# Attention beside a feed-forward gate: queries from raw x, one variance for two layer norms, and TensorE's order in periods of three chunks

**Profiler page.** The page is one execution under the profiler, slowest core; times in us unless marked ns, Lnnn a source line. Parts: engine busy times, 40 slices in busy tenths (PEclk is TensorE's granted clock), DMA queues, the critical chain, the costliest instruction groups (busy, mean ns, idle before and its releaser), DMA issues.

```text
span 174.2 us, 3285 instructions; the slowest of 8 cores (171.3 to 174.2 us)
## 1 busy us (share of the span) xinstructions
PE 156.9 (90%) x993; PEld 62.1 (36%) x993; DVE 85.0 (49%) x201; ACT 142.3 (82%) x145; POOL 39.3 (23%) x52
## 2 busy tenths in 40 slices
PE   5978889998799989999999999999999899888770
PEld 5957323332323322433332234333232233222160
DVE  1776617687843795244444942235667126200070
ACT  3033899778869999899999999899999999999700
POOL 4020000345670312144433130000100005840000
PEclk9996999999999999999999999999999999999997
DMA  5895000017999999990000000000000000030001
GB/s 113 215 326 197 4 0 0 0 39 136 120 125 111 117 131 110 112 98 2 0 0 4 0 2 2 0 4 0 0 4 0 0 0 0 6 90 0 0 9 38
DMA packets 9591, 9.21 MB, mean 53 GB/s; under 512 B 1121, under 2 KB 8802, under 8 KB 9314
## 3 DMA queue, kind: packets, MB, share of 16 engines
q1 hardware_dynamic: 9570, 8.94, 34.0%
HBM read 3.70 MB, written 0.52 MB: 24 GB/s over the span
## 4 chain that ended last, share of the span: by engine, by line
PE 64%; issue 12%; ACT 10%; DVE 10%; POOL 0%; DVEq 0%; ACTq 0%; POOLq 0%
PE accs L1091 24%; PE scores L1051 16%; ACT ring L518 10%; PE accs L1033 6%; PE accs L1043 6%; PE accs L928 4%; PE accs L1008 2%; PE accs L1107 1%; PE scores L928 1%; DVE own_diag L606 1%; PE accs L938 1%; DVE ln_rstd L580 1%; DVE ln_tmp L575 1%; DVE w_top L782 1%; DVE hn L585 1%
## 5 line engine op out<-in xcount | busy, mean ns | idle before, releaser
L518 ACT ACTIVATE ring<-scores,shift 128x1024 f32<-128x1024 f32 x128 | 133.4, 1128 | 10.3 <-PE scores L1051 9.5
L1091 PE MATMUL accs<-ring,values 128*32 128x512 f32 x512 | 68.2, 604 | 5.9 <-ACT ring L518 5.3
L1051 PE MATMUL scores<-queries,keys 64*128 64x512 f32 x256 | 47.6, 449 | 0.0
L1051 PEld LDWEIGHTS scores<-queries,keys 64*128 64x128 f32 x256 | 19.6, 186 | 52.7 <-issue 52.7
L710 DVE SCALAR_TENSOR_TENSOR u<-accs,s_quarter,u 128x512 f32<-128x512 f32 x16 | 12.0, 751 | 20.5 <-PE accs L1043 20.5
L1091 PEld LDWEIGHTS accs<-ring,values 128*32 128x32 f32 x512 | 10.5, 107 | 28.7 <-issue 28.4
L443 POOL TENSOR_SCALAR y_hi<-xn 128x512 fp32r<-128x512 f32 x8 | 4.9, 618 | 36.9 <-DVE xn L691 36.9
L682 DVE SCALAR_TENSOR_TENSOR y_pre<-accs,cols,y_pre 128x512 f32<-128x512 f32 x8 | 6.0, 750 | 12.0 <-PE accs L1033 12.0
L732 DVE STREAM_TRANSPOSE acc_T<-accs 128x256 f32<-128x256 f32 x8 | 3.1, 428 | 17.4 <-PE accs L1091 17.4
L445 POOL TENSOR_TENSOR y_lo<-xn,y_hi 128x512 fp32r<-128x512 f32 x8 | 10.4, 1298 | 1.2
L928 PE MATMUL accs<-ident 128*128 128x128 f32 x46 | 8.5, 364 | 1.9 <-POOL ident L393 1.9
(11 more groups left out here) (107 smaller groups left out, 125.7 us busy)
## 6 DMA issues: line engine op xcount, KB each, us to landing
w_int<-fc_q SPq DMA_DIRECT2D x2, 1024.0 KB, 9.5
keys<-q_hi SPq DMA_DIRECT2D x12, 128.0 KB, 6.7
keys<-q_lo SPq DMA_DIRECT2D x12, 128.0 KB, 7.9
queries<-q_hi SPq DMA_DIRECT2D x12, 64.0 KB, 6.6
queries<-q_lo SPq DMA_DIRECT2D x12, 64.0 KB, 7.9
x_in<-x_rows SPq DMA_DIRECT2D x4, 128.0 KB, 3.5
xT<-x_cols SPq DMA_DIRECT2D x1, 512.0 KB, 12.3
out_cols<-res SPq DMA_DIRECT2D x4, 128.0 KB, 1.8
```

Source lines behind the costliest of these rows:

```text
L518: act.activation(ring[:, n % RING, :], score_ps[n % SCORE_SLOTS], ACT.Exp, bias=0.0 if again else shift[:, g:g + 1], scale=SCALE).then_inc ...
L1051: mm = pe.matmul(target[:, b * QT:(b + 1) * QT], keys[half, g, c, :], queries[half, g, 4 * h:4 * h + 4, :].rearrange("p c n -> p (c n)"), ...
L1091: mm = pe.matmul(acc_ps[g % 2][q * VW:(q + 1) * VW, :], values[:, g, c, :], ring[:, (2 * t + q // 2) % RING, q % 2 * QT:(q % 2 + 1) * QT], ...
```

**Old kernel.**

| What | Value |
|---|---|
| times of three runs, us | 175.7, 191.46, 192.09 (median 191.46) |
| profiled execution, us | 175.83 |
| its span (slowest core 6), us | 174.2; the cores 171.3 to 174.2 |
| granted clock, mean of a core | 0.983 to 0.994 |
| PE (TensorE) busy | 156.9 us, 90% of the span |
| ACT (ScalarE) busy | 142.3 us, 82%: 128 exponentials of scores 133.4, eight tanh 5.1, two gate exponentials 1.3, the opening the rest |
| DVE (VectorE) busy | 85.0 us, 49% |
| POOL (GpSimd) busy | 39.3 us, 23% |
| chain that ended last | PE 64%, issue 12%, ACT 10%, DVE 10% |

**Task.**

```python
def _layernorm(x, eps=1e-5):                 # over the last axis
    return (x - mean(x)) / sqrt(var(x) + eps)

x  = L0_attn_x                               # (2, 2048, 256), float32
xn = _layernorm(x)
# attention: 16 heads over rows of reshape(HEADS, b, s, 16); q, k and v are the same
q  = einsum('bse,oe->bso', xn, wq) + bq
qh = kh = vh = q.reshape(16, b, s, 16)
attn = softmax(einsum('hbqd,hbkd->hbqk', qh, kh) / sqrt(256))
s  = einsum('bse,oe->bso', einsum('hbqk,hbkd->hbqd', attn, vh).reshape(b, s, 256), wu) + bu
# feed-forward on the same xn, with a second layer norm
h  = (xn - mean(xn)) * rsqrt(var(xn) + 1e-5) * gamma + beta
z  = silu(h @ dequant(fc1) + b1) @ dequant(fc2) + b2      # 256 -> 1024 -> 256
g  = silu(xn + 0.5 * z)
out = x + s * g
```

**Modification.** In the opening, q is multiplied from raw x (a transposed copy that is loaded, over ScalarE's queue, beside x) and only then corrected by the rows' mean and scale: minus the column sums of wq times the mean is added, then the row is scaled and bq added. Group 0's keys are spread and turned in quarters, the first in the opening and three as side units. The second layer norm takes its scale from the first one's variance, and GpSimd writes both normalised forms from x. The side units are renumbered (42 instead of 41 beside the three projections), and TensorE's order comes in periods of three chunks with three side units in periods 2 to 10 and two in the others. Three halves are scored ahead at the start instead of two.

```diff
-WARM = (34, 6, 6, 18)
-HIDDEN_STEPS = 6
-REST_STEPS = 10
+WARM = (14, 12, 18)
+REST_STEPS = (9, 7, 9)
 RING = 6
...
+KEYS0, TURN_Q, TURN_H, TURN_X, TOP, FC1, FC2 = 0, 3, 5, 7, 9, 10, 10 + EH * FC
 SIDE = FC2 + EH * FC
 PROJECT_FROM = 4
-FIRST_SIDE = 2
+FIRST_SIDE = 0
+FULL_PERIODS = range(2, 11)
 def pe_order():
-    steps = [(range(0, 2), False, range(0), False)]
-    for t in range(CHUNKS):
-        steps.append((range(min(2 * t + 2, HALVES), min(2 * t + 4, HALVES)), True, range(t, t + 1), False))
+    steps, half, t = [(range(0, SCORE_SLOTS), False, range(0), False)], SCORE_SLOTS, 0
+    for period in range(-(-CHUNKS // 3)):
+        full = period in FULL_PERIODS
+        for halves, before, chunks, behind in ((2, full, 1, True), (3, full, 2, False), (1, False, 0, not full)):
+            steps.append((range(half, min(half + halves, HALVES)), before, range(t, min(t + chunks, CHUNKS)), behind))
+            half, t = steps[-1][0].stop, steps[-1][2].stop
     return steps
...
-        query_bank = [bank[4], acc_ps[0]]
-        key_bank = [bank[5], acc_ps[1], acc_ps[0], acc_ps[1]]
-        x0_ps, q0_ps, top0_ps = bank[0][:, 0:EH * P], bank[1][:, 0:EMB], bank[3][:, 0:P]
+        query_bank = [bank[4], bank[5]]
+        key_bank = [bank[2], acc_ps[1], acc_ps[1], acc_ps[1]]
+        raw_ps = [bank[0][:, 0:EMB], acc_ps[0][:, 0:EMB], acc_ps[0][:, EMB:2 * EMB], acc_ps[1][:, 0:EMB]]
+        bc_ps, top0_ps = bank[1], bank[3][:, 0:P]
+        minus_w_sum, bq_bc = columns_bc[:, 0, :], columns_bc[:, 1, :]
+        FIRST_KEYS, REST_KEYS = slice(0, 4), slice(4, CH)
+        def spread_keys(part, which):
+            return key_rows[:, which, :, part, :]
+        def row_part(part, which):
+            n = which.stop - which.start
+            return (q0_hi, q0_lo)[part][:, which, :].bitcast(F32).unsqueeze(2).to_broadcast([P, n, 2 * COPIES, HD])
...
-            sp.dma_start(wq_sb[:, :, :], wq_t).then_inc(wq_loaded, 16)
-            sp.dma_start(bq_sb[:, :], bq_row).then_inc(bq_loaded, 16)
             for g in range(1, GROUPS):
                 sp.dma_start(x_in[:, g, :], x_rows[g]).then_inc(x_loaded[g], 16)
             sp.dma_start(cols[:, :], columns).then_inc(cols_loaded, 16)
             sp.dma_start(w1_int[:, :], fc1_q).then_inc(w_loaded[0], 16)
             sp.dma_start(w2_int[:, :], fc2_q).then_inc(w_loaded[1], 16)
             sp.dma_start(wu_sb[:, :, :], wu_t).then_inc(late_loaded, 16)
-            sp.dma_start(xT[:, :, :], x_cols.rearrange("h p n -> p h n")).then_inc(late_loaded, 16)
...
+            square(0)
             pool.wait_ge(q0_hi_ready, 1)
             pool.tensor_scalar(query_rows[:, :, 0, :, :], q0_hi[:, :, :].bitcast(F32).unsqueeze(2)
                                .to_broadcast([P, CH, 2, HD]), 1.0, 0.0, ALU.mult, ALU.add).then_inc(query_hi_spread, 1)
-            square(0)
-            def split_q(h):
-                pool.wait_ge(q_cols_ready, h + 1)
-                pool.tensor_scalar(q_hi[:, :, h, :], q_cols[:, :, h, :], 1.0, 0.0, ALU.mult, ALU.add).then_inc(q_hi_ready, 1)
-                pool.wait_ge(q_hi_ready, h + 1)
...
+                .then_inc(key_hi_spread[1], 1)
             for g in range(1, GROUPS):
+                pool.wait_ge(q_rows_ready, g)
+                pool.tensor_copy(values[:, g, :, 0:HD].rearrange("p (c h) d -> p h c d", h=EH),
+                                 q_rows[:, g, :].rearrange("p (h d c) -> p h c d", h=EH, d=HD)).then_inc(values_ready, 1)
                 square(g)
+            def normalise_rows(dst, first, done):
+                for g in range(GROUPS):
+                    pool.tensor_scalar(dst[:, g, :], x_in[:, g, :], ln_mv[:, g, 0:1], ln_rstd[:, first + g:first + g + 1],
+                                       ALU.subtract, ALU.mult).then_inc(done, 1)
+            normalise_rows(hn, GROUPS, hn_ready)
+            normalise_rows(xn, 0, xn_ready)
             round_weights(0)
...
+            act.dma_start(xT[:, :, rows_of(0)], x_cols[:, :, rows_of(0)].rearrange("h p n -> p h n")).then_inc(x0_cols_loaded, 16)
+            act.dma_start(wq_sb[:, :, :], wq_t).then_inc(wq_loaded, 16)
+            act.dma_start(bq_sb[:, :], bq_row).then_inc(bq_loaded, 16)
+            act.dma_start(xT[:, :, P:ROWS], x_cols[:, :, P:ROWS].rearrange("h p n -> p h n")).then_inc(x_cols_loaded, 16)
             act.wait_ge(ones_ready, 1)
             act.activation(warm_exp[:, :], ones[:, 0:1], ACT.Exp)
-            act.wait_ge(x0_turned, 1)
-            act.activation(xnT[:, :, rows_of(0)], x0_ps.rearrange("p (h n) -> p h n", h=EH), ACT.Copy)\
-                .then_inc(xnT_ready[0], 1)
+            act.wait_ge(bc_in_psum, 1)
+            act.activation(columns_bc[:, :, :].rearrange("p r e -> p (r e)"), bc_ps, ACT.Copy).then_inc(bc_saved, 1)
             act.wait_ge(q0_hi_ready, 1)
-            act.activation(key_rows[:, :, :, 0, :], q0_hi[:, :, :].bitcast(F32).unsqueeze(2)
-                           .to_broadcast([P, CH, 2 * COPIES, HD]), ACT.Copy).then_inc(key_hi_spread, 1)
+            act.activation(spread_keys(0, FIRST_KEYS), row_part(0, FIRST_KEYS), ACT.Copy).then_inc(key_hi_spread[0], 1)
             act.wait_ge(q0_lo_ready, 1)
             act.activation(query_rows[:, :, 1, :, :], q0_lo[:, :, :].bitcast(F32).unsqueeze(2)
                            .to_broadcast([P, CH, 2, HD]), ACT.Copy).then_inc(query_lo_spread, 1)
-            for i in range(2):
-                act.wait_ge(query_bank_turned, i + 1)
-                act.activation(queries[:, 0, i * 4:(i + 1) * 4, :].rearrange("p c n -> p (c n)"), query_bank[i], ACT.Copy)\
-                    .then_inc(queries0_ready, 1)
...
+                    dve.scalar_tensor_tensor(out=ln_rstd[:, part], in0=ln_tmp[:, part], scalar=1.5,
+                                             in1=ln_rstd[:, part], op0=ALU.add, op1=ALU.mult).then_inc(step, 1)
                     yield
-                dve.wait_ge(step, count)
-                for g in each:
-                    dve.tensor_scalar(dst[:, g, :], src[:, g, :], ln_mv[:, g, 0:1], ln_rstd[:, g:g + 1],
-                                      ALU.subtract, ALU.mult).then_inc(done, 1)
+                    count += 1
+            def centre(g):
+                dve.wait_ge(bc_saved, 1)
+                dve.wait_ge(raw_in_psum, g + 1)
+                dve.scalar_tensor_tensor(out=q_rows[:, g, :], in0=minus_w_sum, scalar=ln_mv[:, g, 0:1], in1=raw_ps[g],
+                                         op0=ALU.mult, op1=ALU.add).then_inc(centred, 1)
+            def scaled(out, g, layout):
+                return dve.scalar_tensor_tensor(out=out, in0=q_rows[:, g, :].rearrange(layout, h=EH, d=HD),
+                                                scalar=ln_rstd[:, g:g + 1], in1=bq_bc.rearrange(layout, h=EH, d=HD),
+                                                op0=ALU.mult, op1=ALU.add)
+            def first_norm():
+                step = ln_step[0]
+                dve.wait_ge(x_loaded[0], 16)
+                dve.bn_stats(stats[:, 0, :], x_in[:, 0, :]).then_inc(step, 1)
+                dve.wait_ge(step, 1)
+                dve.bn_aggr(ln_mv[:, 0, :], stats[:, 0, :]).then_inc(step, 1)
+                dve.wait_ge(step, 2)
+                dve.tensor_scalar(ln_half[:, 0:1], ln_mv[:, 0, 1:2], EPS, -0.5, ALU.add, ALU.mult).then_inc(step, 1)
+                newton = inverse_deviation(step, 3, 0, 1)
+                for _ in range(4):
+                    next(newton)
+                centre(0)
+                for _ in newton:
+                    pass
+                dve.wait_ge(step, 3 + 2 + 2 * NEWTON)
+                dve.wait_ge(centred, 1)
+            def rest_norm():
+                step = ln_step[1]
+                for g in range(1, GROUPS):
+                    dve.wait_ge(x_loaded[g], 16)
+                    dve.bn_stats(stats[:, g, :], x_in[:, g, :]).then_inc(step, 1)
                     yield
-            def save_values(g, source):
-                return dve.tensor_copy(values[:, g, :, 0:HD].rearrange("p (c h) d -> p h c d", h=EH),
-                                       source.rearrange("p (h d c) -> p h c d", h=EH, d=HD))
+                for g in range(1, GROUPS):
+                    dve.wait_ge(step, g)
+                    dve.bn_aggr(ln_mv[:, g, :], stats[:, g, :]).then_inc(step, 1)
+                    yield
+                for g in range(1, GROUPS):
+                    dve.wait_ge(step, LATER + g)
+                    centre(g)
+                    yield
+                dve.tensor_scalar(ln_half[:, 1:GROUPS], ln_mv[:, 1:GROUPS, 1], EPS, -0.5, ALU.add, ALU.mult).then_inc(step, 1)
+                yield
+                dve.tensor_scalar(ln_half[:, GROUPS:2 * GROUPS], ln_mv[:, :, 1], -0.5 * (1.0 + EPS), -0.5 * EPS * EPS,
+                                  ALU.mult, ALU.add).then_inc(step, 1)
+                yield
+                yield from inverse_deviation(step, 2 * LATER + 2, 1, 2 * GROUPS)
+                dve.wait_ge(step, 2 * LATER + 2 + 2 + 3 * NEWTON)
```

(157 more changed lines are left out.)

162 lines of the change are left out of this document (67 added, 95 removed).

**Forecast.** ScalarE was taken to set the time, its work and the tail unchanged; an earlier start and less idle gave 175.7 - 3.6 - 3.1 = 169.0 us, range 166.0 to 173.0.

**After the run.** The kernel now needs 9.0% more time.

| | before | after |
|---|---|---|
| time, us | 175.7 | 191.33, median of 4 runs (190.65 to 192.53) |
| profiled execution, its span | 175.83, 174.2 | 191.56, 190.0 |

The kernel became slower: the ratio is 1.0899, with a 95% interval of 1.0803 to 1.0994.

What follows compares the result with a forecast made beforehand.

Steps and rivals of the forecast that it cites:

- The tail: Behind ScalarE's last exponential: the change leaves the 9.7 us in which ScalarE does nothing as they are.
- The idle: ScalarE's idle time between first and last exponential: falls from 6.8 to about 3.7 us, 3.1 us off the time.
- The idle of the late stretch: At 100 to 140 us ScalarE loses 2.7 us; two side units in three chunks should free most of it.
- The start: Opening up to the first exponential: starts near 14.3 us, 3.6 us earlier, with the rounded part some 2 us earlier.
- The way in which it was to be not faster: VectorE empties the bank late, TensorE stalls 0.8 us in nine three-unit periods, 176 us; chances 0.21 within 2%, 0.08 slower.

**Why the prediction was wrong.**

It said 169.0 us, 166 to 173, and faster; the kernel took 191.33 us. Two causes carry the loss, each shown by a run. The first is TensorE's order, the periods of three chunks: with the old order put back alone the changed kernel took 185.07 us, 6.3 us less, and the new order alone in the kernel before took 188.48 us, 13 us more than 175.4. The second is that the inputs of the early side units came late: with the old order back, and VectorE's statistics of groups 1 to 3 and GpSimd's normalised forms moved to the opening as well, it took 178.32 us, and the ratio to the kernel before fell from 1.0541 to 1.0087, some 7 to 8 us.

**The tail.** The prediction let the stretch behind ScalarE's last exponential stand as it was, 9.7 us. This step failed, and by the order. Nine periods take three side units and the others two, so the last unit stands behind chunk 59 instead of 50 of 0 to 63. The gate then ends behind the scores: its last exponential at 171.69 us, then reciprocals, products and results in a row on VectorE and GpSimd, the last stores after 181 us. From the end of ScalarE's last exponential to the end of the span it is 14.64 us, before 9.75; with the old order put back alone 9.14, and with the new order alone in the kernel before 13.88. The prediction costed the units by what they take on TensorE and never asked when the last of them ends, and what follows it.

**The idle.** The prediction had ScalarE idle for 6.8 us between its first and last exponential and took this down to 3.7 us. The sign was wrong, and the 6.8 us too: it came from adding the busy times of groups whose instructions overlap, and by the windows ScalarE is idle for 9.0 us there before, and for 18.3 us after. Most of the rise lies in the early stretch: between the first exponential and the first tanh the time beyond the exponentials rose from 5.1 to 11.8 us. TensorE takes its matmuls in order here, so a side unit without its input holds up the scores behind it: the unit that turns hn, the rows of the second layer norm, waited 3.37 us for GpSimd, and ScalarE stood for 5.78 us. GpSimd took 1.22 us for each of its four rows of hn (VectorE 0.41 us before), from 39.4 us on, behind values and squares. Those wait for VectorE, whose statistics of groups 1 to 3 began only at 21.0 us (they ended at 8.4 us before); the steps of the inverse deviations then stood in its queue behind the key units and ended at 34.3 us, though VectorE was idle for 3.45 and 2.20 us in between. Before, hn was ready at 41.4 us and its first turn, behind chunk 8, came at 42.0 us, with 22 halves scored ahead of it; now the turn stands behind chunk 6, and only 17 were scored when TensorE stood. Giving hn to VectorE alone brought nothing (191.86 us): VectorE then emptied the banks later. With the old order, and statistics and GpSimd's forms early together, the surplus of this stretch was 4.2 us on a median core and 5.8 on the slowest, where it was 12.9 with the old order alone. Which of the two moves did it was not separated.

**The idle of the late stretch.** Two units in three chunks were to free most of the 2.7 us that ScalarE loses where each chunk has one. They do not: the last 67.4 us up to the end of its last exponential hold 64 of its operations before and after, with 2.94 us idle before and 2.84 after, now in fewer and longer gaps (up to 1.00 us where nearly all were 0.20). In the periods of three units tanh now waits for VectorE's y_pre (0.69 to 1.48 us). From first tanh to last exponential the surplus is 10.3 us against 8.3, and 8.1 with the old order back.

**The start.** The first exponential was to come 3.6 us earlier. It came 2.3 us later on the slowest core (20.14 against 17.88 us). The prediction had the product of group 0 run beside the statistics, and the rounded part begin 2 us earlier, at some 9.3 us; it began at 12.55 us, before at 11.34. wq arrived, its sums and the product took until 10.9 us, the correction follows them, and then four steps of the inverse deviation that stood behind the correction in VectorE's queue, though VectorE had been idle for 4.28 us. Then the products of groups 1 to 3, asked for ahead of the keys, waited for x until 11.88 us and took 4.58 us while the clock was granted at 0.57, and 1.47 us of identity turns followed, so the first keys were turned at 17.62 us although they were spread at 14.98. The prediction allowed for the landing of wq and the copy of its sums, but not for the half clock after TensorE had waited, nor for what stands ahead of the keys. The start does count: over the eight cores of the change the first exponential lies at 17.53 to 20.14 us and the span at 185.8 to 190.0 us, each core's 168.3 to 169.9 us after its first exponential. With the products of groups 1 to 3 moved behind the first scores (192.5 us) three cores, on which the product of group 0 took 1.13 us, started at 15.86 to 16.79 us, but the five on which it took 2.08 us at 18.59 to 20.57, and the slowest core sets the time. No run here had both on all cores.

**The way in which it was to be not faster** was near in kind: banks emptied too late for bunched units. In the kernel before with the new order this is what is seen at 36 to 52 us, waits of 1.57 and 1.64 us for VectorE. But it was put in the periods' steady part at 0.8 us each, and the tail was not in it.

By stretches of the slowest core the losses add up: start 2.3, to the first tanh 6.7, to the last exponential 2.0, behind it 4.9, in all 15.9 of the 15.8 us between the spans. The two causes do not add: the order costs 13 us where inputs are early and 6.3 where the early stage waits for inputs anyway.

The Trainium skill, "Trainium Architecture — The Big Picture", section "The five engines, in one table", advises against streaming elementwise work on GpSimd and calls it 2 times slower than VectorE; here the same normalisation took 1.22 against 0.41 us, three times.

**What to carry to other kernels.**

Where side work is spread between the steps of a bound engine, look up when its last piece ends and what chain hangs on it: units that fit the idle time but end later push their successors behind the end. An in-order queue turns a late input of a side unit into a stall of the main work, so place a unit where its input is ready by the trace, and start the statistics that feed it in an opening where their engine idles, but not ahead of what the first scores wait for. Cost an opening's matmuls at the clock that is granted after waiting, not at that of the busy middle.

**What the runs showed of the hardware.**

The price of a stall of TensorE is larger than the stall. After it had stood for 3.37 us at 41 to 44.5 us, its clock was granted at 0.50 (1.2 instead of 2.4 GHz) at 44 to 48 us, six score products took 1.65 us and the weighing of two chunks 2.62 us; with the clock back at 52 to 60 us they took 0.96 and 1.92 us, and ScalarE lost another 1.75 us. The Trainium skill, "TensorE: Matmul & The Clock Gate", section "What's actually happening", describes a clock that is halved by default and released by activity; the trace agrees, with 0.50 behind the stall and 1.00 in the busy middle.

GpSimd's operation with two scalars from columns took 1.22 us on 128x256 (4.87 us for four), and its operation with constants 0.61 us on 128x512 in the same profile: four times as long for an element.
